# Query and key blocks of a fused attention kernel: ScalarE takes the root of step t+2, instead of step t+1, in step t

**Profile.** How to read it: one execution, slowest core, us unless ns; L and a number is a source line. 1 busy time by engine, 2 the same in 40 slices (tenths; PEclk the granted TensorE clock), 3 DMA queues, 4 the chain that set the end, 5 groups by cost and what they waited for, 6 DMA issues and landing times.

```text
span 1580.0 us, 33020 instructions
## 1 busy us (share of the span) xinstructions
PE 1498.0 (95%) x9270; PEld 1276.6 (81%) x9271; DVE 1200.1 (76%) x2290; ACT 919.7 (58%) x2629; POOL 575.2 (36%) x519
## 2 busy tenths in 40 slices
PE   6999999996999999989999999999999999899898
PEld 6466666764777777769999999999999998788686
DVE  2667767777599999987888888888888888455663
ACT  2236656651456566557877787877787776232241
POOL 1012222217166666673444444444444441000200
PEclk7999999997999999989999999999999999999899
DMA  6414676337534346545888888898888894577531
GB/s 209 160 59 181 219 250 221 100 100 252 200 97 130 100 136 203 153 126 181 260 285 282 291 282 282 281 291 280 288 277 290 279 340 148 189 261 240 183 118 54
DMA packets 221813, 326.90 MB, mean 207 GB/s; under 512 B 21715, under 2 KB 161619, under 8 KB 217844
## 3 DMA queue, kind: packets, MB, share of 16 engines
q1 hardware_dynamic: 178052, 209.09, 41.6%
q0 software_dynamic: 23968, 84.54, 16.1%
q10 hardware_dynamic: 19664, 31.73, 5.5%
HBM read 266.70 MB, written 58.59 MB: 206 GB/s over the span
## 4 chain that ended last, share of the span: by engine, by line
PE 78%; DVE 7%; DMA 5%; ACT 4%; issue 4%; POOL 1%; ACTq 1%; SPq 1%; DVEq 0%; POOLq 0%
PE ps L1240 13%; PE ps L1226 7%; PE ps L1046 6%; PE ps L1215 4%; PE ps L1213 4%; PE ps L1214 4%; PE ps L1242 3%; PE ps L1154 3%; PE ps L1156 3%; PE ps L1155 3%; PE ps L1282 3%; PE ps L1283 3%; PE ps L1284 3%; PE ps L1070 3%; PE ps L1072 3%
## 5 line engine op out<-in xcount | busy, mean ns | idle before, releaser
L1240 PE MATMUL ps<-stage,cache 128*128 128x128 f32 x2048 | 270.6, 275 | 0.6 <-DVE ot_sb L1770 0.5
L1240 PEld LDWEIGHTS ps<-stage,cache 128*128 128x128 f32 x2048 | 251.6, 192 | 1.1 <-issue 1.0
L624 POOL DMA_INDIRECT cache<-in_v_pages,value_rows x120 | 134.9, 1124 | 231.7 <-PE ps L1242 202.3
L1731 DVE TENSOR_TENSOR key_lo<-cache,key_hi 128x544 fp32r<-128x544 f32 x256 | 201.8, 788 | 3.7 <-ACT key_hi L829 3.7
L870 ACT ACTIVATE p_all<-p_all,negmax 128x544 f32<-128x544 f32 x256 | 187.5, 732 | 0.2 <-DVE negmax L1750 0.2
L1750 DVE CUSTOM_DVE_ANT_0 p_all<-ps,mask_all 128x544 f32<-128x544 f32 x256 | 183.2, 716 | 1.4 <-issue 1.0
L880 ACT ACTIVATE stage<-ps 128x256 f32<-128x256 f32 x256 | 98.2, 384 | 130.5 <-PE ps L1227 123.9
L1213 PE MATMUL ps<-key_hi,query_hi 128*128 128x288 f32 (+1 forms) x512 | 169.3, 331 | 0.0
L829 ACT ACTIVATE key_hi<-cache 128x544 fp32r<-128x544 f32 x256 | 163.9, 640 | 2.9 <-DMA cache<-in_k_pages 2.9
L1226 PE MATMUL ps<-ident,p_all 128*128 128x128 f32 x1024 | 154.9, 274 | 7.3 <-ACT p_all L870 7.1
L1550 DVE TENSOR_TENSOR w_lo<-cache,w_hi 128x1024 fp32r<-128x1024 f32 x94 | 114.6, 1220 | 59.1 <-ACT w_hi L701 59.1
(11 more groups left out here) (243 smaller groups left out, 3597.6 us busy)
## 6 DMA issues: line engine op xcount, KB each, us to landing
cache<-in_k_pages SPq DMA_DIRECT2D x512, 128.0 KB
cache<-in_experts SPq DMA_DIRECT2D x16, 1536.0 KB, 7.3
rope_dram<-stage SPq DMA_DIRECT2D x80, 256.0 KB, 2.5
q_all<-rope_dram SPq DMA_DIRECT2D x32, 512.0 KB, 3.8
arena<-o_dram SPq DMA_DIRECT2D x30, 448.0 KB, 3.9
arena<-inverse_dram SPq DMA_DIRECT2D x30, 448.0 KB, 4.8
routed_dram<-arena ACTq DMA_DIRECT2D x47, 256.0 KB, 2.0
o_dram<-acc ACTq DMA_DIRECT2D x32, 256.0 KB
```

Source lines behind the costliest of these rows:

```text
L1240: mm(bank(6)[:, 0:P], v_sb[slot][:, c, hk * D:(hk + 1) * D], pt_sb[n % 2][:, c * P:(c + 1) * P], start=c == 0, stop=False)
L1731: nc.vector.tensor_tensor(key_lo[:, slot, :, keys], k_sb[slot][:, :, keys], key_hi[n % RING][:, :].rearrange("p (c k) -> p c k", k=PSIZE), ...
```

**Old kernel.**

| what | value |
|---|---|
| time, median of 3 executions | 1579.8 us (1577.57 to 1580.83) |
| profiled execution, its own time | 1581.86 us |
| profiled execution, span | 1580.0 us |
| TensorE matmul busy | 1498.0 us, 95% |
| VectorE busy | 1200.1 us, 76% |
| ScalarE busy | 919.7 us, 58% |
| GpSimd busy | 575.2 us, 36% |
| granted TensorE clock, mean | 0.974 of full speed |
| root L802, x80 | first at 431.2, last at 698.7 us |
| transposes L1178, x320 | first at 435.9, last at 706.5 us |

**Computes.**

```python
q = einsum('bsd,ed->bse', x, Wq).reshape(bsz, seqlen, 32, 128)
k = einsum('bsd,ed->bse', x, Wk).reshape(bsz, seqlen, 8, 128)
def rmsnorm(t, w):
    return t * rsqrt(mean(t * t, axis=-1) + 1e-6) * w
q, k = rmsnorm(q, q_norm_w), rmsnorm(k, k_norm_w)
q, k = rope(q, pos), rope(k, pos)      # rotate halves of each head by cos and sin of the position
```

**Modification.** In step t ScalarE used to take the root of step t+1, whose squares it had summed two steps of its program earlier; now it takes the root of step t+2, whose squares it summed at the end of the step before. The two roots ahead of the first step are taken right after their squares. The root of step t waits, as before, for the reciprocal of step t-2, since they share a buffer. The other engines' programs are as they were.

```diff
                 for g in range(G):
                     t = n * G + g
-                    if g < G - 1 or not final:
-                        root(t + 1, (g + 1) % 2)
+                    if g < G - 2 or not final:
+                        root(t + 2, g % 2)
                     if final and g == G - 2:
                         query_high(0, 0, DMA)
                         key_high(0, 0, K_DMA, first=True)
...
             for t in range(2):
                 square(t, t, first=True)
-            root(0, 0)
+                root(t, t)
             square(2, 2)
             rope_block(0, 1, 3 * DMA, first=True)
```

**After the run.** The kernel now needs 1.3% less time.

| what | before | after |
|---|---|---|
| time, median of 4 executions each | 1580.19 us | 1558.69 us (1557.57 to 1559.51) |
| ratio, 95% interval | | 0.9867 (0.9849 to 0.9884) |
| span of the profiled execution | 1580.0 us | 1555.8 us |
| VectorE idle until L802, whole span | 32.3 us, 42 times | 5.7 us, 3 times |

The account below looks back on a forecast made before the run. The prediction took a loop over TensorE, ScalarE and VectorE to bound the steps where the change acts. Savings of 18 us in the blocks and 2 us at the tail gave 1579.8 - 20 = 1560 us, within 1556 to 1568 us.

Parts of the forecast that it names:

- The limit after the change: In pairs of steps with a weight split, TensorE becomes the limit at 6.40 us, VectorE just below at 6.35 us.
- The size in the blocks: In nine blocks of four pairs of steps, each pair saves 0.50 us, 18 us in all.
- The tail: At the end of the last block, the tail shortens by up to 2.6 us, counted as 2.
- The way to slower: VectorE's sum, beside GpSimd's products, stretches 0.5 us a step: pair 7.35 us, time 1596 us; chance of slower 0.03.
- one loop: In the steps, projection, squares, late root, VectorE's sum and TensorE's transposes bind; a pair with one split takes 6.90 us.

**Why the prediction was right, and where its account of the loop was thin.**

The measured outcome, 1580.2 to 1558.7 us, has one main cause: ScalarE took the root of a step only behind the squares of the next step (and, in every second step, behind a piece of weight split), so that in the pairs of steps with a split a loop through TensorE, ScalarE and VectorE took 6.9 us where TensorE alone needs 6.4. With the root behind its own squares, the loop no longer binds, and TensorE's pace is left. Between TensorE's transposes, 33 pairs of steps took 6.93 us on average before and take 6.40 us now. That is 17.6 of the 21.5 us; the rest comes from the entry and the tail.

**The limit after the change.** The prediction took TensorE's pace from the last block, which has no splits, 3.19 us a step. Measured: 6.40 us a pair. With VectorE's weight split cut to 16 of 512 columns in the changed kernel, the time from the first to the last transpose stayed at 250.8 us. Right. It also put VectorE just below TensorE, at 6.35 us a pair, and that was too high: in the pair of the changed kernel from 584.00 to 590.40 us, VectorE was idle for 0.55 us waiting for the transposes and for 0.49 us waiting for ScalarE's split, so it needed 6.40 - 0.55 - 0.49 = 5.36 us. Its operations had become shorter, as the last section shows.

**The size in the blocks.** It counted 36 pairs at 0.50 us, 18 us. The stretch between the first and last transpose fell by 20.0 us, from 270.8 to 250.8 us. With only the roots before the first step and those of the last block moved, it fell by 2.1 us, which is the tail: 17.9 us are left. The total is right, but partly by luck: 33 pairs were slow, not 36 (the first pair was not, and in the last block but one ScalarE splits weights in the first two pairs only), and each lost 0.53 us, not 0.50.

**The tail.** It counted 2 us. Before, ScalarE took the last two roots at 698.03 and 698.70 us, and VectorE took them up one after the other; after, they come at 671.05 and 674.27 us, the last but one a step earlier. From the last projection matmul to the last reciprocal it was 700.9 - 696.1 = 4.8 us, and is 674.7 - 672.2 = 2.5 us. The reciprocals before:

```profile
L1689 DVE RECIPROCAL rinv<-rms x80: 163/177/180, 431.6 to 700.9; 128x4 f32<-128x4 f32 x80
```

and after:

```profile
L1689 DVE RECIPROCAL rinv<-rms x80: 163/166/181, 424.6 to 674.7; 128x4 f32<-128x4 f32 x80
```

**The entry, which the prediction left out.** The diff also takes root 0 ahead of the squares of step 1. ScalarE's timeline at the first squares before:

```profile
426.07 0.28 ACT L795 ACTIVATE mask_all<-ps 128x128 f32<-128x128 f32 x1 [2.40 <-PE ps L1156]
...
429.95 1.28 ACT L802 ACT_TABLE_LOAD   x1
431.25 0.30 ACT L802 ACTIVATE rms<-ssq,eps 128x4 f32<-128x4 f32 x1
```

and after:

```profile
421.73 0.28 ACT L795 ACTIVATE mask_all<-ps 128x128 f32<-128x128 f32 x1 [2.41 <-PE ps L1156]
...
422.89 1.28 ACT L802 ACT_TABLE_LOAD   x1
424.18 0.30 ACT L802 ACTIVATE rms<-ssq,eps 128x4 f32<-128x4 f32 x1
```

From the first squares to the first root it was 5.18 us and is 2.45 us; the load of ScalarE's function table, 1.28 us, and the wait for the second projection used to stand one behind the other. From the first squares to the first transpose it was 435.9 - 426.1 = 9.8 us, and is 429.7 - 421.7 = 8.0 us. With only the first two roots and those of the last block moved it is 432.7 - 424.7 = 8.0 us too, and so it is in the changed kernel with the short split on VectorE, 432.3 - 424.3 us, though the value projections ahead of it took longer there. This missing term of 1.8 us is about the difference between the forecast of 20 us and the 21.5 us measured.

**The way to slower did not come.** The prediction feared that VectorE's sum (L1705), running ahead, would be stretched by GpSimd. Its median was 681 ns before and 682 ns after.

**What held the pair before.** The prediction named one loop, through squares, root, reciprocal, sum and transposes. The direction was right; that there are two loops of almost one length, only the experiments showed. In the kernel before, TensorE's transposes start at:

```profile
577.58 0.66 PE L1178 MATMUL ps<-ident,p_all 128*128 128x128 f32 x4
...
584.54 0.60 PE L1178 MATMUL ps<-ident,p_all 128*128 128x128 f32 x4
588.17 0.66 PE L1178 MATMUL ps<-ident,p_all 128*128 128x128 f32 x4 [0.28 <-DVE p_all L1705]
591.41 0.61 PE L1178 MATMUL ps<-ident,p_all 128*128 128x128 f32 x4
```

Those at 584.54 us show no idle time of the matmuls, but the weight loads that belong to them did wait for the sum:

```profile
584.47 0.43 PEld L1178 LDWEIGHTS ps<-ident,p_all 128*128 128x128 f32 x4 [0.20 <-DVE p_all L1705]
```

Between them, on ScalarE, come squares, weight split and root:

```profile
581.03 0.28 ACT L795 ACTIVATE mask_all<-ps 128x128 f32<-128x128 f32 x1 [1.39 <-PE ps L1156]
...
582.05 0.65 ACT L735 ACTIVATE w_hi<-wstage 128x512 fp32r<-128x512 f32 x1
582.57 0.31 ACT L802 ACTIVATE rms<-ssq,eps 128x4 f32<-128x4 f32 x1
```

and on VectorE, behind the reciprocal at 582.91 us, two sums with a weight split between them:

```profile
583.73 0.68 DVE L1705 TENSOR_TENSOR p_all<-p_all 128x512 f32<-128x512 f32 x1
...
585.48 1.23 DVE L1590 TENSOR_TENSOR w_lo<-wstage,w_hi 128x512 fp32r<-128x512 f32 x1
...
587.43 0.68 DVE L1705 TENSOR_TENSOR p_all<-p_all 128x512 f32<-128x512 f32 x1
```

Follow what waits for what from the transposes at 577.58 us: TensorE's next projection, the squares at 581.03, ScalarE's split at 582.05, the root at 582.57, the reciprocal, the first sum at 583.73, the transposes at 584.54 us. That is a loop over two steps, 584.54 - 577.58 = 6.96 us. Or go on along VectorE: its split at 585.48, the second sum at 587.43, the transposes at 588.17 us, 10.59 us for three steps, and one step of TensorE to 591.41 us: 13.83 us for four, or 6.91 us a pair. Both loops hold ScalarE's split (0.52 us, from 582.05 to 582.57), and only the longer one holds VectorE's. This is arithmetic on one stretch of the trace, and it fits what was measured on the 33 slow pairs:

- With the root ahead of ScalarE's split, but still behind the next squares, the short loop has 6.96 - 0.52 = 6.44 us and the long one (13.83 - 0.52) / 2 = 6.66 us a pair. The 33 pairs took 6.66 us on average; the stretch from the first to the last transpose fell by 9.2 us, and the kernel took 1571.5 us.
- With VectorE's split shortened by 0.5 us in the kernel before, the short loop stays as it is, and little is saved; the pairs took 6.91 us, the stretch fell by 1.0 us, and the kernel took 1579.5 us.
- With both, both loops come down to TensorE's 6.4 us, within 0.04 us; the pairs took 6.41 us, the stretch fell by 17.4 us, and the kernel took 1561.3 us.

The first two figures were worked out behind their runs; that both cuts together would bring back TensorE's pace was said ahead of the third. The change itself needs neither cut. The root behind a step's squares is now that step's own, and VectorE needs it one step later than the root that stood there before. So the same chain spans one step more, for which TensorE needs 3.2 us more, and it no longer binds.

**What to carry to other kernels.**

When an engine waits on a small operation, look at what stands ahead of that operation in its own engine's program and belongs to a later step: moving the small operation one step forward took 1.3% off here without removing any work. The gain is the difference between the loop and the pace of the next limit, and that pace can often be read from a stretch of the same trace in which the loop doesn't bind, here the last block. When cutting one suspected cost does nothing, it isn't thereby harmless: two loops can have almost one length, and then both cuts together give more than the sum of each alone, here 17.4 us against 9.2 and 1.0 us.

**What the runs showed of the hardware.**

A VectorE operation on only 16 columns lasted until GpSimd's product beside it had ended. In the kernel before with the root ahead of ScalarE's split and VectorE's split cut to 16 columns, VectorE's short split:

```profile
578.86 0.70 DVE L1591 TENSOR_TENSOR w_lo<-q_all,w_hi 128x16 fp32r<-128x16 f32 x1
```

and GpSimd's product at the same time:

```profile
578.35 1.18 POOL L605 TENSOR_TENSOR p_all<-cache,ot_sb 128x256 f32<-128x256 f32 x1
```

The one ended at 579.56 us, the other at 579.53 us. So cutting 512 columns to 16 saved only 1.22 - 0.70 = 0.52 us. In the changed kernel with the short split, where VectorE mostly reached it after GpSimd's product, most of these splits took 0.17 us.

The full operations fit the same picture: with two SBUF operands they took 1.22 us where GpSimd's product was already running, and 0.69 us where they began together with it or at its end, as at 584.00 and 585.19 us in the changed kernel. GpSimd's side shows the same. In the changed kernel with the short split, its product L605 took 0.73 us where it was first, and VectorE's product, begun at 580.09 us, took 1.21 us. In the changed kernel it took 1.29 us where VectorE's product began with it, at 584.00 us:

```profile
580.01 0.73 POOL L605 TENSOR_TENSOR p_all<-cache,ot_sb 128x256 f32<-128x256 f32 x1
```

```profile
584.00 1.29 POOL L605 TENSOR_TENSOR p_all<-cache,ot_sb 128x256 f32<-128x256 f32 x1
```

VectorE's busy time fell from 1200.1 to 1173.6 us with the same instructions, and mostly here: the cosine products (L1699) fell from 97.3 to 83.1 us and the splits (L1590) of these steps from 42.9 to 29.4 us. The Trainium skill, SBUF — State Buffer, "Who interferes with whom", states that a VectorE instruction with two SBUF inputs contends with a GpSimd instruction that reads SBUF, and that the one that issues second is blocked until the first has finished. The end times above, 579.56 and 579.53 us, agree with that. So a VectorE engine that is no longer the limit may get idle time and shorter operations at once, and its busy share before overstates what it needs.
